# Separate semaphore for the first values, query stores on two queues, and the output bias added in three lots

## Chip, cores and metric

The kernel runs on one core of a Trainium2 chip. The metric is the device time of one execution in microseconds (us), from several executions of the same program.

## What is computed

Two layers over x of 8 batches x 512 positions x 256 features, with a context of the same shape. What matters here is the end of the first layer and the second one:

```
x = x + L0_xattn(layernorm(x), ctx, ctx, mask)       # one head of 256, softmax, layernorm
x = x + L0_ffn(layernorm(x))                         # quantised gate, up and down, 704 wide
# the second layer's attention: 16 heads of 16
Q = split_heads(layernorm(x) @ W_q.T + b_q)
K = split_heads(ctx @ W_k.T + b_k); V = split_heads(ctx @ W_v.T + b_v)
probs = softmax(Q @ K.T / sqrt(16))
x = x + merge_heads(probs @ V) @ W_o.T + b_o
# a gated recurrence over the 8 batches (state 512 x 256); its last state enters every row
x = x + L1_ffn(layernorm(x))
```

## The kernel before

The program runs in four phases, each a block of instruction streams that starts when every engine has ended the block ahead of it: `attend` (the first attention, and keys and values of the second), `ffn_up`, `ffn_down` and `heads`. The keys, queries and values of the second attention go through scratch memory in HBM (`k_scratch`, `q_scratch`, `v_scratch`), because they come back in another layout.

**The end of `ffn_down`.** Per batch and per half c of the features, TensorE projects the queries, ScalarE takes their high part (`q_high`, L1175), VectorE their low part (`q_low`, L1259), and SyncE issues two stores of 256 KB into `q_scratch`, one per part (L1139), after the low part is there. SyncE also loads the stacks of queries and keys of the first two groups (`EARLY = 2`) of batch 0 in this phase.

**`heads`.** Attention goes in groups of four heads, four groups to a batch, so 32 groups. A step (b, st) is one of 64 per batch; `timeline()` runs through them on every engine. In a step TensorE makes one transposed product of scores for the exponentials (L1875, `s2`) and one product of scores for the row maxima (L1884, `s1`) of the step 30 ahead (`LEAD`). So there is a lead-in of 30 steps ahead of (0, 0), in which only L1884 and filler products (`idle_products`, L1863) run. VectorE reduces each `s1` to minus the row maxima (L1648). At st = 1, 17, 33 and 49 it splits the 16 finished columns of maxima into a high and a low part (L1659, L1661; the first time it also copies the identity, L1657); each part adds one to `split_done`. TensorE turns these parts (the M jobs, L1907), ScalarE copies the turned rows (L1546), and SyncE copies them into two more rows of each query stack (`shift`, L1494, four copies, `shift_in`), which the L1875 products of that group need. ScalarE takes the exponentials (L1532). Every fourth step there is a burst of eight products of probabilities and values (L1896).

**Loads.** SyncE issues everything in program order: for group n the queries (L111, four transfers), the keys (L120 and L121, four) and the values (L1486, one), all on the semaphore `stack_in[g]`, 9 x 16 a group. The key stacks of groups 2 and 3 need rows of ones first, four memsets of GpSimd (`set_ones`, L104), and these wait until all query stores have landed, as the same memory held the queries. The load of group 3 stands behind `shift(0)`.

**The output bias.** `bo_row`, 128 x 256, is loaded by SyncE behind the loads of group 2 (L1504). GpSimd adds it to the eight batches of x in eight instructions of 128 x 1024 (L1785), behind its memsets. The first reader is VectorE at (1, 25) (`x_biased`).

Of the kernel before, what the change touches and what calls it, by code (L numbers as in the profile page):

```python
# [25 lines left out]
F32 = mybir.dt.float32  # L26
# [3 lines left out]
ALU = mybir.AluOpType  # L30
# [5 lines left out]
P = 128  # L36
B, S, D = 8, 512, 256
KC = D // P
# [1053 lines left out]
def ffn_down(m, sb):  # L1092
# [30 lines left out]
    def q1(b, part, c):  # L1123
# [3 lines left out]
        return h[:, KC * part + c, S:2 * S].bitcast(F32R)  # L1127

    with nc.Block() as block:
        @block.sync  # L1130
        def _(sp):
# [3 lines left out]
            for b in range(B):  # L1135
                for c in range(KC):
                    sp.wait_ge(s["q_lo"], KC * b + c + 1)
                    for part in range(2):
                        sp.dma_start(m["q_scr"][b, part, :, NH // KC * c:NH // KC * (c + 1)].rearrange("d h s -> h d s"),  # L1139
                                     q1(b, part, c).bitcast(F32)).then_inc(q1_out[b % 2], 16)  # L1140
                if 1 <= b <= EARLY:
                    sp.wait_ge(q1_out[0], 16 * 4)
                    load_queries(m, sp, 0, b - 1, m["q_st"][b - 1])

        @block.scalar
        def _(act):
# [23 lines left out]
            def q_high(b):  # L1170
                for c in range(KC):
                    act.wait_ge(s["q_full"], KC * b + c + 1)
                    if c == 0:
                        wait(act, q1_out[b % 2], 16 * 4 * (b // 2))
                    nc.scalar.activation(q1(b, 0, c), q_bank(c)[:, :], ACT.Identity,  # L1175
                                         bias=m["bq1"][:, c:c + 1]).then_inc(s["q_hi"], 1)

            nc.scalar.activation(h[:, 0:HALF, 0:S], h[:, 0:HALF, 0:S], ACT.Identity, bias=round_c[:, 0:1],
# [229 lines left out]
def heads(m, sb):  # L1408
# [22 lines left out]
    stats, mv, rs, var_eps = sb("stats", [P, ST, 6]), sb("mv", [P, ST, 2]), sb("rs", [P, ST]), sb("var_eps", [P, ST])  # L1431
    names = ("const_in", "bo_in", "x_biased", "shift_in", "split_done", "gated", "s2_full", "exp_done", "burst_done", "out_done",
             "s1_full", "max_done", "shared_full", "shared_hi", "shared_free", "half_full", "long_free",
# [38 lines left out]
    with nc.Block() as block:  # L1472
        @block.sync
        def _(sp):
# [8 lines left out]
            def load_values(b, g):  # L1483
                n = NG * b + g
                wait(sp, s["burst_done"], 4 * (n - 3))
                sp.dma_start(values[:, g, :, :], m["v_scr"][b:b + 1, g].rearrange("o (t p) w -> p (o t) w", p=P))\  # L1486
                    .then_inc(stack_in[g], 16)

            def shift(n):
                sp.wait_ge(s["shared_free"], done(SHARED_ORDER, M_JOBS[n]))  # L1490
                for j in range(2):
                    for r in range(2):
                        row, at = STRIP * j + TERM_ROWS + r, 4 * j + 2 * r
                        sp.dma_start(q_st[n % NG][row:row + 1, :, :].bitcast(F32), shift_rows[at:at + 2, :].bitcast(F32))\  # L1494
                            .then_inc(s["shift_in"], 16)

            for g in range(EARLY):
                load_values(0, g)
            for half in range(2):
                sp.wait_ge(m["q1_out"][half], 16 * 4 * (B // 2))  # L1500
            for g in range(EARLY, 3):
                load(0, g)
                load_values(0, g)
            sp.dma_start(bo_row, A["L1_xattn_b_o"].partition_broadcast(P)).then_inc(s["bo_in"], 16)  # L1504
            for n in range(NG * B):
# [265 lines left out]
        def _(pool):  # L1771
            steps = Chain(pool, s["pool"])
            for half in range(2):
                pool.wait_ge(m["q1_out"][half], 16 * 4 * (B // 2))
# [7 lines left out]

            pool.wait_ge(s["bo_in"], 16)
            for b in range(B):
                nc.gpsimd.tensor_tensor(x[:, b * ST:(b + 1) * ST, :], x[:, b * ST:(b + 1) * ST, :],  # L1785
                                        bo_row.unsqueeze(1).broadcast_to([P, ST, D]), ALU.add).then_inc(s["x_biased"], 1)
            for st, b in timeline():
# [30 lines left out]
        def _(pe):  # L1818
# [47 lines left out]
            for st, b in timeline():  # L1866
# [10 lines left out]
                if leads(st, b):  # L1877
                    ahead = st + LEAD
                    g, tile, head = ahead // 16 % NG, ahead % 16 // 4, head_of(ahead)
                    if ahead % 16 == 0:  # L1880
                        pe.wait_ge(stack_in[g], STACK_IN * (b + ahead // STEPS + 1))
                    wait(pe, s["max_done"], STEPS * b + ahead - 1)
# [3 lines left out]
                if st % 4 == BURST and 4 <= n - BURST <= STEPS * B:  # L1886
# [4 lines left out]
                    if kc == 0:  # L1891

                        group = (n - BURST - 4) // 16
                        wait(pe, s["out_done"], group)
                    for j in range(GH):
# [136 lines left out]
```

## Time and profile before

| | us |
|---|---|
| median of 3 executions | 1121.62 |
| lowest, highest | 1119.75, 1126.72 |
| the profiled execution | 1125.6 |
| its span in the trace | 1123.7 |
| busy in the span: PE, DVE, ACT, POOL | 956.6, 847.8, 673.8, 288.6 |

PE is TensorE's products, PEld its weight loads, DVE VectorE, ACT ScalarE, POOL GpSimd, SP SyncE; a q behind a name is the engine's queue of issues. `heads` begins at about 473 us of the span. Times of rows are microseconds from the start of the span, and the durations come from this one profiled execution.

### The profile page before, as it was taken

The numbers are of one execution on the slowest core, as the hardware profiler recorded it, in microseconds if no ns is written. First come the engines' busy times: TensorE is split into PE (matmuls) and PEld (weight loads), VectorE is DVE, ScalarE is ACT, GpSimd is POOL, SyncE is SP. The second block draws the span as 40 slices with busy tenths as digits, with TensorE's granted clock in tenths as the row PEclk, the third lists the DMA queues.
The fourth block names the chain that finished last, engine by engine and source line by source line (L and its number), as shares of the span: only waits on it lengthen the run. The fifth ranks groups of instructions, "written<-read, shape, count | busy, mean of one in ns | idle before, by whom it ended". The sixth has DMA issues, their size and how long they took to land.

```text
span 1123.7 us, 18904 instructions
## 1 busy us (share of the span) xinstructions
PE 956.6 (85%) x6603; PEld 613.1 (55%) x6610; DVE 847.8 (75%) x1722; ACT 673.8 (60%) x1152; POOL 288.6 (26%) x306
## 2 busy tenths in 40 slices
PE   5788999997377478497999999999999999999990
PEld 4677888886132255362444554555555555555660
DVE  4778889888699688586887687787878879684237
ACT  5555555664388687204665667666767677676423
POOL 4115454546323155151000110111102011020204
PEclk9899999999599689856998999999999999999995
DMA  8435333331011014521222212212122122110004
GB/s 275 127 100 173 120 112 104 108 102 34 19 38 28 28 42 138 161 69 31 73 61 52 62 45 71 56 52 69 53 55 68 47 62 65 43 36 2 1 6 149
DMA packets 76441, 82.52 MB, mean 73 GB/s; under 512 B 41152, under 2 KB 55360, under 8 KB 76352
## 3 DMA queue, kind: packets, MB, share of 16 engines
q1 hardware_dynamic: 75936, 81.23, 24.7%
q8 instruction: 52, 0.85, 0.3%
q14 instruction: 37, 0.30, 0.1%
q10 hardware_dynamic: 416, 0.13, 0.0%
HBM read 54.34 MB, written 26.48 MB: 72 GB/s over the span
## 4 chain that ended last, share of the span: by engine, by line
PE 45%; DVE 7%; ACT 2%; issue 1%; DMA 0%; POOL 0%; POOLq 0%; ACTq 0%; DVEq 0%
PE banks L1853 13%; PE banks L1875 10%; PE banks L1896 10%; PE banks L1884 3%; DVE heads_minus_max L1648 3%; PE banks L1943 2%; PE banks L1863 2%; ACT heads_prob L1532 2%; PE banks L1918 1%; PE banks L1912 1%; DVE xwo L1754 1%; PE banks L1907 1%; DVE heads_stats L1682 1%; DVE heads_max_parts L1659 1%; DMA heads_values<-v_scratch 0%
## 5 line engine op out<-in xcount | busy, mean ns | idle before, releaser
L1648 DVE TENSOR_REDUCE heads_minus_max<-banks 128x1 f32<-128x512 f32 x512 | 340.4, 687 | 116.3 <-PE banks L1884 111.1
L1532 ACT ACTIVATE heads_prob<-banks 128x512 f32<-128x512 f32 x512 | 296.1, 597 | 185.9 <-PE banks L1875 180.7
L1896 PE MATMUL banks<-heads_prob,heads_values 128*32 128x512 f32 x1024 | 140.1, 620 | 0.0
L1884 PE MATMUL banks<-k_stack,q_stack 48*128 48x512 f32 x256 | 113.8, 472 | 10.1 <-DMA heads_values<-v_scratch 9.7
L1884 PE MATMUL banks<-heads_k_stack,heads_q_stack 48*128 48x512 f32 x256 | 111.7, 461 | 8.6 <-DVE heads_minus_max L1648 8.5
L1875 PE MATMUL banks<-q_stack,k_stack 50*128 50x512 f32 x256 | 108.1, 446 | 1.7 <-ACT heads_prob L1532 1.6
L1875 PE MATMUL banks<-heads_q_stack,heads_k_stack 50*128 50x512 f32 x256 | 103.4, 435 | 5.3 <-ACT heads_prob L1532 4.7
L1794 POOL TENSOR_TENSOR heads_gate_i<-heads_gate_i,heads_gate_g 128x1024 f32<-128x1024 f32 x7 | 16.8, 2404 | 263.1 <-ACT heads_gate_g L1563 263.1
L1875 PEld LDWEIGHTS banks<-q_stack,k_stack 50*128 50x128 f32 x256 | 45.9, 189 | 64.5 <-ACT heads_prob L1532 43.8
L1875 PEld LDWEIGHTS banks<-heads_q_stack,heads_k_stack 50*128 50x128 f32 x256 | 45.6, 186 | 58.2 <-ACT heads_prob L1532 48.8
L1853 PE MATMUL banks<-heads_x_parts,weights 64*128 64x512 f32 x504 | 76.1, 403 | 0.4 <-ACT heads_gate_i L1563 0.4
L1853 PE MATMUL banks<-c_parts,weights 64*128 64x512 f32 x504 | 75.3, 397 | 0.0
L1884 PEld LDWEIGHTS banks<-k_stack,q_stack 48*128 48x128 f32 x256 | 49.5, 198 | 21.3 <-DMA heads_values<-v_scratch 10.1
L1066 PE MATMUL banks<-ffn_up_xqT,gate_up 128*128 128x512 bf16 (+1 forms) x185 | 46.4, 390 | 17.2 <-ACT ffn_up_xqT L945 10.7
L1780 POOL TENSOR_TENSOR c_parts<-heads_c,c_parts 128x512 fp32r<-128x512 f32 x16 | 21.0, 1317 | 153.8 <-ACT c_parts L1568 92.1
L1853 PEld LDWEIGHTS banks<-c_parts,weights 64*128 64x128 f32 x504 | 48.7, 185 | 15.2 <-issue 7.2
L750 PE MATMUL banks<-attend_v,attend_probT 128*128 128x256 f32 x384 | 54.1, 292 | 3.1 <-DVE attend_probT L604 3.0
L1884 PEld LDWEIGHTS banks<-heads_k_stack,heads_q_stack 48*128 48x128 f32 x256 | 46.3, 189 | 15.6 <-DVE heads_minus_max L1648 14.5
L1853 PEld LDWEIGHTS banks<-heads_x_parts,weights 64*128 64x128 f32 x504 | 47.7, 185 | 11.9 <-PE banks L1853 2.0
L750 PEld LDWEIGHTS banks<-attend_v,attend_probT 128*128 128x128 f32 x384 | 49.6, 194 | 4.2 <-DVE attend_probT L604 3.2
L750 PE MATMUL banks<-attend_k,attend_q 128*128 128x512 f32 x192 | 48.3, 394 | 2.5 <-DVE attend_q L584 1.7
L1863 PE MATMUL banks<-weights 64*128 64x512 f32 x142 | 43.9, 524 | 0.6 <-DVE x L1675 0.6
(293 smaller groups left out, 1981.9 us busy)
## 6 DMA issues: line engine op xcount, KB each, us to landing
mask_in<-in_mask SPq DMA_DIRECT2D x8, 1024.0 KB, 5.6
k_scratch<-attend_k SPq DMA_DIRECT2D x64, 128.0 KB
q_scratch<-h SPq DMA_DIRECT2D x32, 256.0 KB
v_scratch<-attend_v SPq DMA_DIRECT2D x32, 168.0 KB, 6.2
heads_values<-v_scratch SPq DMA_DIRECT2D x32, 168.0 KB
ctx_in<-in_ctxT SPq DMA_DIRECT2D x8, 512.0 KB, 6.5
x<-in_x SPq DMA_DIRECT2D x8, 512.0 KB, 6.5
k_stack<-k_scratch SPq DMA_DIRECT2D x32, 128.0 KB
```

The lines of the kernel that those rows point to most:

```text
L750: last = nc.tensor.matmul(to, stationary(a, k), moving(c, k), start=(n == 0), stop=(n == 3 * k_chunks - 1))
L1066: last = nc.tensor.matmul(bank[0:rows(i), :], w[:, k, i * P:i * P + rows(i)], xqT[:, k, :], start=(k == 0), stop=(k == KC - 1))
L1532: nc.scalar.activation(prob[:, kc % 2, head, :], s2[st % 2], ACT.Exp, scale=0.25).then_inc(s["exp_done"], 1)
L1648: nc.vector.tensor_reduce(minus_max[:, tile, head:head + 1], s1[st % 2], AX_X, ALU.max, negate=True).then_inc(s["max_done"], 1)
L1780: nc.gpsimd.tensor_tensor(c_parts[:, 1, c, :], c2[:, c, :], c_parts[:, 0, c, :].bitcast(F32), ALU.subtract).then_inc(s["state_lo"], 1)
L1794: steps.link(nc.gpsimd.tensor_tensor(gate["i"][:, :, :], gate["i"][:, :, :], gate["g"][:, :, :], ALU.mult))
L1853: last = nc.tensor.matmul(to, stationary[rows], moving[rows], start=(not second and i == 0), stop=(second and i == len(lists[c]) - 1))
L1863: nc.tensor.matmul(long_banks[j][:, :], W[WF][rows, 0, 0, 0:P], W[WI][rows, 0].rearrange("p k d -> p (k d)"), start=True, stop=True)
L1875: nc.tensor.matmul(s2[st % 2], k_st[g][at, slot, kc * P:(kc + 1) * P], q_st[g][at, slot, :], start=True, stop=True).then_inc(s["s2_full"], 1)
L1884: nc.tensor.matmul(s1[st % 2], q_st[g][at, slot, tile * P:(tile + 1) * P], k_st[g][at, slot, :], start=True, stop=True).then_inc(s["s1_ful ...
L1896: last = nc.tensor.matmul(out_bank[32 * j:32 * j + 32, :], values[:, g, kc, VW * j:VW * j + 32], prob[:, kc % 2, j, :], start=(kc == 0), s ...
L1943: last = nc.tensor.matmul(to, stationary[rows], moving[rows], start=(first and n == 0 and i == 0), stop=(last_terms and n == 1 and i == le ...
```

## The change

Three edits, at the seam between `ffn_down` and `heads` and in the first steps of `heads`.

1. The values of groups 0 and 1 of batch 0 signal a semaphore of their own, `early_values`. TensorE's wait ahead of a group's first L1884 asks for 16 less on the stacks of these two groups, and a new wait for both loads of values stands at the first burst.
2. In the last batch the stores of the high query part are issued by ScalarE, each behind its own cast, and SyncE issues only those of the low part.
3. The bias row is the first transfer that SyncE issues in `heads`. GpSimd adds it to batches 0 and 1 ahead of its wait for the query stores and of its memsets, to batches 2 to 4 once the first group's maxima are split (`split_done` 2), and to batches 5 to 7 once the second group's are (`split_done` 4).

```diff
+    def send_queries(eng, b, parts, c):
+        for part in parts:
+            eng.dma_start(m["q_scr"][b, part, :, NH // KC * c:NH // KC * (c + 1)].rearrange("d h s -> h d s"),
+                          q1(b, part, c).bitcast(F32)).then_inc(q1_out[b % 2], 16)
...
                     sp.wait_ge(s["q_lo"], KC * b + c + 1)
-                    for part in range(2):
-                        sp.dma_start(...)
+                    send_queries(sp, b, (1,) if b == B - 1 else (0, 1), c)
...
+                    if b == B - 1:
+                        act.wait_ge(s["q_hi"], KC * b + c + 1)
+                        send_queries(act, b, (0,), c)
...
             def load_values(b, g):
+                here = s["early_values"] if n < EARLY else stack_in[g]
                 sp.dma_start(values[:, g, :, :], ...)\
-                    .then_inc(stack_in[g], 16)
+                    .then_inc(here, 16)
...
+            sp.dma_start(bo_row, A["L1_xattn_b_o"].partition_broadcast(P)).then_inc(s["bo_in"], 16)
             for g in range(EARLY):
                 load_values(0, g)
...
-            sp.dma_start(bo_row, A["L1_xattn_b_o"].partition_broadcast(P)).then_inc(s["bo_in"], 16)
...
         def _(pool):
+            pool.wait_ge(s["bo_in"], 16)
+            add_bias(0, 2)
+            pool.wait_ge(s["x_biased"], 2)
             for half in range(2):
                 pool.wait_ge(m["q1_out"][half], 16 * 4 * (B // 2))
             set_ones(m, pool, [(g, k_st[g]) for g in range(EARLY, NG)])
...
-            pool.wait_ge(s["bo_in"], 16)
-            for b in range(B):
-                nc.gpsimd.tensor_tensor(...)
+            pool.wait_ge(s["split_done"], 2)
+            add_bias(2, 5)
+            pool.wait_ge(s["split_done"], 4)
+            add_bias(5, B)
...
-                        pe.wait_ge(stack_in[g], STACK_IN * (b + ahead // STEPS + 1))
+                        pe.wait_ge(stack_in[g], STACK_IN * (b + ahead // STEPS + 1) - 16 * (g < EARLY))
...
                         group = (n - BURST - 4) // 16
+                        if group == 0:
+                            pe.wait_ge(s["early_values"], 16 * EARLY)
                         wait(pe, s["out_done"], group)
```

`add_bias(first, end)` issues the same addition as before for each batch in its range.

## Rows read from the trace of the kernel before

**Rows 1.** Chain of waits, 472 to 540: start, duration, what, how many merged.

```profile
473.13 5.00 DMA heads_values<-v_scratch
...
478.17 0.79 PE banks L1884
...
505.22 5.89 DVE heads_max_parts L1659
...
513.55 1.86 PE banks L1896 x8
...
528.53 0.99 PE banks L1896 x8
...
538.82 1.00 PE banks L1896 x8
```

**Rows 2.** Waits grouped, 455 to 530: total us, times, longest.

```profile
PE banks L1884 <- DMA heads_values<-v_scratch: 9.7, 1, 9.7
```

**Rows 3.** Timeline of VectorE: start, us, engine, line, operation, operands, count, [idle before].

```profile
483.00 1.41 DVE L1648 TENSOR_REDUCE heads_minus_max<-banks 128x1 f32<-128x512 f32 x2 [0.16 <-PE banks L1884]
...
491.74 0.17 DVE L1659 CAST heads_max_parts<-heads_minus_max 128x16 fp32r<-128x16 f32 x1
...
501.90 3.29 DVE L1648 TENSOR_REDUCE heads_minus_max<-banks 128x1 f32<-128x512 f32 x5 [0.16 <-PE banks L1884]
```

**Rows 4.** Timeline of GpSimd.

```profile
477.16 3.95 POOL L104 MEMSET heads_k_stack<- 32x1024 f32 x4 [16.03 <-DMA q_scratch<-h]
492.47 18.59 POOL L1785 TENSOR_TENSOR x<-x,xwo 128x1024 f32<-128x1024 f32 x8 [11.36 <-DMA xwo<-in_L_xattn_b_o]
```

**Rows 5.** Stages: length, busy of each engine (count), granted clock, DMA share, GB/s.

```profile
468.50:472.00 3.50, 0.00 (x0) 0.00 (x0) 0.85 (x2) 0.69 (x1) 0.00 (x0) 0.98 0.52 188
472.00:478.00 6.00, 0.00 (x0) 0.00 (x0) 0.00 (x0) 1.28 (x1) 0.84 (x1) 0.50 0.63 202
478.00:502.50 24.50, 24.26 (x91) 15.30 (x91) 19.67 (x31) 0.59 (x1) 12.97 (x9) 0.50 0.24 62
502.50:506.00 3.50, 3.50 (x21) 1.98 (x18) 3.44 (x6) 2.18 (x4) 3.50 (x2) 0.99 0.47 118
...
512.00:526.50 14.50, 14.08 (x55) 5.14 (x57) 7.34 (x12) 5.62 (x10) 0.00 (x0) 0.50 0.02 2
526.50:540.00 13.50, 12.94 (x90) 5.92 (x88) 10.99 (x20) 9.64 (x18) 0.00 (x0) 1.00 0.28 74
```

**Rows 6.** Timelines of SyncE's issues, from three windows.

```profile
422.11 3.72 SPq L111 DMA_DIRECT2D q_stack<-q_scratch  x4
...
470.03 2.10 SPq L1139 DMA_DIRECT2D q_scratch<-h  x2
...
470.92 1.21 SPq L1139 DMA_DIRECT2D q_scratch<-h  x1
...
481.21 1.73 SPq L111 DMA_DIRECT2D heads_q_stack<-q_scratch  x4
...
485.75 0.51 SPq L1504 DMA_DIRECT2D xwo<-in_L_xattn_b_o  x1
495.79 2.46 SPq L1494 DMA_DIRECT2D q_stack<-heads_shift_rows  x4
...
498.73 2.07 SPq L111 DMA_DIRECT2D heads_q_stack<-q_scratch  x4
```

**Rows 7.** Timeline of ScalarE at the seam.

```profile
468.53 0.69 ACT L1175 ACTIVATE h<-banks,bq 128x512 fp32r<-128x512 f32 x1 [0.71 <-PE banks L1332]
472.88 1.28 ACT L1522 ACT_TABLE_LOAD   x1 [3.66 <-PEq L1129]
```

**Rows 8.** The end of the DMA traffic of group 3's load, by stages.

```profile
508.50:509.00 0.50, 0.00 (x0) 0.00 (x0) 0.50 (x1) 0.00 (x0) 0.50 (x2) 1.00 0.15 37
509.00:509.50 0.50, 0.00 (x0) 0.00 (x0) 0.50 (x1) 0.00 (x0) 0.50 (x1) 0.91 0.01 2
```

**Rows 9.** Timeline of TensorE, the first product of (0, 0).

```profile
503.25 0.40 PE L1875 MATMUL banks<-q_stack,k_stack 50*128 50x512 f32 x1
```

## Prediction before the run

> **What bounds the kernel now.** I read the chain of waits first, because nothing in the change touches the steady pace of the attention steps. It shows two places in this stretch where the set-ending chain is not a TensorE product. Entering the last phase it begins with a DMA, `heads_values<-v_scratch`, issued at 473.13 and taking 5.00 us, with TensorE's first score product at 478.17 right behind it [rows 1]. The grouped waits put 9.7 us of TensorE idleness on that DMA [rows 2]. The second place is a copy of 128x16 numbers on VectorE (L1659) that takes 5.89 us on the chain [rows 1]; the same copy took 0.17 us one group earlier [rows 3]. The timeline of GpSimd says why: eight bias additions run back to back from 492.47 for 18.59 us, to 511.06 [rows 4], and the long copy ends at 511.11 [rows 1]. The maxima (L1648) that VectorE ran beside the same additions kept their 0.66 us [rows 3], so it is this kind of instruction that is shut out, not VectorE as a whole. The Trainium skill ("SBUF — State Buffer", Who interferes with whom) says that copies, casts and DVE instructions with two SBUF inputs contend with GpSimd for one port pair that is locked for a whole instruction, and that tensor_reduce does not; the rows agree, with 5.89 against 0.17.
>
> Last I read the granted clock by stage, since both gaps are followed by slow products. It is 0.98 until 472, 0.50 (1.2 GHz) from there to 502.5, 0.99 (2.4 GHz) until the stall, and 0.50 again from 512 to 526.5 [rows 5].
>
> **Part 1, the values' own semaphore.** Removed: TensorE's wait for two loads of values. The stacked queries of group 0 were sent from 422.11 [rows 6], so what is late next is the phase's own start. ScalarE resumes there at 472.88 [rows 7], SyncE at 473.13 [rows 1]; I take 472.9 for TensorE. Gain: 478.17 - 472.9 = 5.3 us. The added wait for the values is at the first burst, (0,5), 35 steps on and over 25 us later, so it costs nothing; behind it would be queued all of TensorE's work.
>
> **Part 2, the last query stores on two queues.** The phase ends when SyncE has issued its last two stores: from 470.03, 2.10 us for both, the second 1.21 of it [rows 6]. One goes to ScalarE. If nothing else moves, the barrier comes 0.9 to 1.2 us earlier. Against it: ScalarE now issues a store between its two last casts. It ends the first at about 467.8 and starts the second at 468.53 [rows 7]; an issue of 0.9 to 1.2 us pushes that, and through VectorE's remainder SyncE's last store, by up to 0.6. Between 0.3 and 1.2 I take 0.8, so TensorE starts at 472.1 and parts 1 and 2 together give 6.1 us. The transfers themselves run at a DMA share of 0.52 before this point [rows 5] and I let them land when they did. The Trainium skill ("DMA: Bandwidth & Descriptors", Issuing engines are not separate DMA queues) states that a second issuing engine saves only issue time; no row here shows it, and by it the sum is as it stands.
>
> **Part 3, the bias row loaded first, and the additions in three lots.** The second split of maxima loses its 5.89 us for 0.18: gain 5.7 us, if no lot of additions lies over a split. An addition is 18.59/8 = 2.32 us [rows 4]. The new order on GpSimd is: wait for the bias row, two additions, four memsets, three additions after the first split, three after the second. I follow it:
> the row is issued at about 472.3. The values, issued at that place behind the same stores, took 5.0 us [rows 1]; the bias row itself took 6.7 in the trace (issued 485.75 [rows 6], first addition 492.47 [rows 4]). I take 5.0, as the nearer place: it lands at 477.3. Two additions, 4.65: 482.0. Four memsets, 3.95 us [rows 4]: 485.9. The first split was 491.74 - 478.17 = 13.6 us after the start [rows 1, 3], so now at 485.7, on the edge of the last memset. A memset is just under 1 us, so this costs 0 to 1; I take 0.3. Three additions then last to 493.2. The second split was 27.05 us after the start [rows 1], now 499.2: 6 us of room. The last lot ends at 506.6; the third split is 16 steps on, at about 513. The cover is those two margins; should either go, up to 5.7 us comes back.
>
> The queue moved past is SyncE's. The memsets gate the load of group 2, which was issued from 481.21 [rows 6] and is now issued from 486.0, 4.8 later, while its consumer comes 6.1 earlier. The load of group 3, alike in shape, was issued from 498.73 [rows 6], and its DMA traffic ended at 509.0 [rows 8]: 10.4 us. So group 2 lands at 496.4. Needed at (0,2), about 498.7. Behind that load stand the four small shift copies of group 0: 4.5 us of issue (481.21 to the bias row's 485.75), so they start at 490.5 and end issue at 493.0 by the 2.46 us of before [rows 6]. They land between 495 and, if they queue behind the keys, 496.4 or a little later. They are needed at (0,0): before at 503.25, 25.1 us after the start [rows 1, 9], now 497.2. Margin 0.8 us: no cost in my sum, up to 0.9 if the bias row takes its 6.7.
>
> **Part 4, the clock.** After the stall, bursts (0,5) to (0,17) took 528.53 - 513.55 = 14.98 us at 0.50 [rows 1, 5]; the next twelve steps, at 1.00, took 538.82 - 528.53 = 10.29 [rows 1]. Without the stall TensorE has no idle time before them, so up to 4.7 us more is gained, if the clock is up by (0,0), as it was before (up at 502.5, 24 us after the start, with the first product of (0,0) at 503.25 [rows 5, 9]). It is not sure: the lead-in's activity was the same for 24 us before it rose. So 0 to 4.7. A full-clock lead-in would be worth at most 30 x (0.787 - 0.658) = 3.9 us (VectorE's two maxima with their 0.16 us of idle, against five in 3.29 [rows 3]), but the shift copies cap it at the 0.8 us of margin.
>
> **Sum.** For the profiled execution: 1125.6 - 6.1 - 5.7 + 0.3 - 4.7 = 1109.4. The median of the three runs is 4 us lower than the profiled one. A spread of 7 us between them is of the size of these clock terms, so a median execution may not pay the whole 4.7 today; I take half of it, 2.35. 1121.6 - 6.1 - 5.7 + 0.3 - 2.35 = 1107.8.
>
> **Rivals.**
> *The clock stays low through (0,17).* For: it took 24 us to rise in the lead-in and 14.5 after the stall. Against: it was up just in time before. Gain 11.5 only, or 11.5 less what the median did not pay: 1110.1 to 1112.5. Chance 0.22.
> *GpSimd's chain becomes the bound.* The memsets and the load of group 2 now stand behind the bias row and two additions. It decides from a landing of the row at 478.1; each us beyond that delays (0,0) and (0,2) by one. At the 6.7 us of before: 0.9; with a collision of the memsets with the first split and one more us of queueing, 3: 1108.7 to 1111. Chance 0.15.
> *One large term does not come.* Either TensorE needs more than I think to start the phase, or a split still meets an addition. Without the 5.7 and what the clock brings with it: 1121.6 - 5.8 = 1115.8. Without the 5.3: 1113.1. Chance 0.10.
> *Slower.* One mechanism: the clock stays at 1.2 GHz not only to (0,17) but on through batch 0, whose filler is as thin as the lead-in's. A low step costs 4.7/12 = 0.39 us. From (0,17) to the end of the batch are 47 steps: 18.3 us, against 11.5 gained: 1128.4. It outweighs the gain from 30 low steps on. Against it: after the stall it rose inside this very stretch, and the rows after 526.5 are at 1.00 [rows 5]. Chance 0.03.
> The forecast itself has 0.50, with its own range of 1103.5 to 1111.
>
> **How the numbers follow.** A measurement here can tell about 1% from no change, 11.2 us; the line is at 1110.4. The forecast's half lies below it nearly whole (0.45), of the low clock case a third, of GpSimd's chain most, of the missing term nothing: 0.45 + 0.07 + 0.11 and a little for disturbances the other way, 0.65 faster, 0.32 the same, 0.03 slower. The range takes in the whole 4.7 and a bias row that lands two us early on one side (1121.6 - 20), and a missing large term on the other: 1101.5 to 1116.
>
> **What would show it.** Right: TensorE's first L1884 within 0.5 us of the phase's start; no wait of it on `heads_values`; both early L1659 under 0.3 us; the GpSimd additions in lots of 2, 3 and 3; (0,0) some 25 us after the start; the clock at 1.00 between (0,0) and (0,17). Wrong: TensorE waiting on `shift_rows`, or on `heads_k_stack` at (0,2); a long L1657 or L1659 beside a memset; ScalarE's last cast much later than 468.5; a barrier no earlier than 472.

## The result, and where the time went

The changed kernel takes **1113.56 us** (median of 6 executions, 1111.46 to 1116.32), the kernel before in the same comparison 1121.11 (6 executions, 1119.75 to 1126.72). The ratio is 0.9924, with a 95% interval of 0.9895 to 0.9953. So the change is faster by 0.8%, 7.6 us, where 13.8 were forecast. It lies in the range and on the "within 1%" side of the line at 1110.4, not on the forecast's side. The profiled executions took 1125.6 us before and 1116.32 after (span 1114.4), 9.3 us apart. All three parts of the change did their work; a new wait and a clock that gave less than hoped took part of the gain back.

These are marks of the two traces side by side, in us from the start of the span. They come from the chain of waits, but for two: the first product of (0, 0) before [rows 9], and the start after, which is a line of TensorE's timeline shown below. The last mark is a run of 24 products near the end, long after the lead-in of `heads`.

| mark | before | after | earlier by | of it in this stretch |
|---|---|---|---|---|
| TensorE starts `heads` | 478.17 | 472.46 | 5.71 | +5.71 |
| first product of (0, 0) | 503.25 | 500.91 | 2.34 | -3.37 |
| burst (0, 5) | 513.55 | 505.97 | 7.58 | +5.24 |
| burst (0, 17) | 528.53 | 519.12 | 9.41 | +1.83 |
| burst (0, 29) | 538.82 | 529.43 | 9.39 | -0.02 |
| 24 products of the end | 1092.43 | 1083.18 | 9.25 | -0.14 |

Nothing was lost or won behind (0, 17). The question is the second stretch, which should have been nearly neutral and cost 3.37, and the fourth, where up to 4.7 was hoped for and 1.83 came.

The chain of waits of the kernel after, 494 to 530 (start, duration, what, how many merged), answers to [rows 1]:

```profile
494.73 6.13 DMA q_stack<-heads_shift_rows
500.91 0.79 PE banks L1891
505.97 1.86 PE banks L1914 x8
...
519.12 0.99 PE banks L1914 x8
529.43 1.00 PE banks L1914 x8
```

Both links that [rows 1] showed are gone: no `heads_values<-v_scratch` of 5.00 us ahead of TensorE and no cast of 5.89. A new link stands there, the small shift copies of group 0, which land 6.13 us after the start of the last one's issue. The grouped waits of the kernel after, 455 to 530 (total us, times, longest), say the same:

```profile
POOL x L1783 <- DMA xwo<-in_L_xattn_b_o: 17.8, 1, 17.8
...
PE banks L1891 <- DMA q_stack<-heads_shift_rows: 3.9, 1, 3.9
...
PE banks L1900 <- PEq L1134: 3.4, 1, 3.4
```

The last line answers to [rows 2]: TensorE's wait of 9.7 us for values is now 3.4 us, and it ends with the barrier. The middle line is the new wait, 3.9 us at (0, 0). The first names its root: GpSimd waits for the bias row, in front of everything else it has to do. The timeline of GpSimd after, against [rows 4]:

```profile
479.46 4.70 POOL L1783 TENSOR_TENSOR x<-x,xwo 128x1024 f32<-128x1024 f32 x2 [17.80 <-DMA xwo<-in_L_xattn_b_o]
484.23 3.95 POOL L104 MEMSET heads_k_stack<- 32x1024 f32 x4
488.26 7.01 POOL L1783 TENSOR_TENSOR x<-x,xwo 128x1024 f32<-128x1024 f32 x3
503.81 7.01 POOL L1783 TENSOR_TENSOR x<-x,xwo 128x1024 f32<-128x1024 f32 x3 [8.54 <-DVE heads_max_parts L1668]
```

The memsets end at 488.2 instead of 481.1 before. SyncE's issues after, against [rows 6], follow them by less than 0.1 us:

```profile
472.43 0.37 SPq L1504 DMA_DIRECT2D xwo<-in_L_xattn_b_o  x1
...
488.27 1.73 SPq L111 DMA_DIRECT2D heads_q_stack<-q_scratch  x4
...
492.84 2.45 SPq L1501 DMA_DIRECT2D q_stack<-heads_shift_rows  x4
```

The bias row took 7.0 us from its issue (472.43) to the first addition (479.46). The load of group 2 starts at 488.27, and the shift copies are issued behind it, from 492.84 to 495.29.

VectorE's splits, against [rows 3]:

```profile
484.58 0.67 DVE L1664 CAST ident_r<-ident 128x128 fp32r<-128x128 f32 x1
484.72 0.55 DVE L1666 CAST heads_max_parts<-heads_minus_max 128x16 fp32r<-128x16 f32 x1
...
503.35 0.17 DVE L1666 CAST heads_max_parts<-heads_minus_max 128x16 fp32r<-128x16 f32 x1
```

The second split, 5.89 us before, takes 0.17. The first one met a memset and its two overlapping casts took 0.67 and 0.55 us. TensorE and ScalarE at the seam after, against [rows 7]:

```profile
472.46 0.62 PE L1900 MATMUL banks<-k_stack,q_stack 48*128 48x512 f32 x1 [3.44 <-PEq L1134]
...
468.38 1.18 ACTq L1131 DMA_DIRECT2D q_scratch<-h  x1
469.61 0.69 ACT L1178 ACTIVATE h<-banks,bq 128x512 fp32r<-128x512 f32 x1 [1.26 <-PE banks L1338]
470.33 0.59 ACTq L1131 DMA_DIRECT2D q_scratch<-h  x1
472.43 1.28 ACT L1529 ACT_TABLE_LOAD   x1 [2.13 <-PEq L1134]
```

VectorE takes the low part of the first half of the features at 467.85 before (first line) and at 468.38 after (second line):

```profile
467.85 0.75 DVE L1259 SCALAR_TENSOR_TENSOR h<-banks,bq,h 128x512 fp32r<-128x512 f32 x1 [2.49 <-ACT h L1175]
...
468.38 0.75 DVE L1265 SCALAR_TENSOR_TENSOR h<-banks,bq,h 128x512 fp32r<-128x512 f32 x1 [2.48 <-ACT h L1178]
```

So this execution runs 0.53 us late at this point; from there to the start of the phase it is 4.05 us against 5.03. Part 2 is worth 1.0 us at the barrier. What it does to the transfers is a matter of the experiments.

Last the clock, as in [rows 5] (length, busy of each engine with its count, granted clock, DMA share, GB/s):

```profile
472.00:479.50 7.50, 7.04 (x28) 4.61 (x29) 5.62 (x9) 1.28 (x1) 0.04 (x1) 0.54 0.64 183
479.50:486.00 6.50, 5.78 (x29) 2.59 (x27) 6.33 (x12) 0.00 (x0) 6.38 (x4) 1.00 0.02 4
486.00:500.90 14.90, 10.63 (x40) 6.59 (x40) 9.18 (x14) 0.59 (x1) 9.08 (x6) 0.62 0.43 100
500.90:513.50 12.60, 12.59 (x50) 5.78 (x52) 6.98 (x12) 6.22 (x11) 7.01 (x3) 0.50 0.13 37
513.50:524.00 10.50, 9.73 (x66) 4.36 (x66) 8.16 (x14) 7.47 (x14) 0.00 (x0) 1.00 0.28 72
```

TensorE runs at 2.4 GHz for 6.5 us of the lead-in, which it never did before, and falls back. The first 12.6 us from (0, 0) on are at 1.2 GHz. Hence (0, 5) to (0, 17) took 13.15 us: 14.98 before, 10.29 for twelve steps at full clock [rows 1].

### The profile page after: what moved, and what is told of

It reads as the page before. It is cut to its first block, busy times and chain, and to the rows that moved or that the text cites. A ratio compares the mean times of both kernels' runs of the same rounds, so it can differ in the third digit from the quotient of the medians.

```text
span 1114.4 us, 18906 instructions
## 1 busy us (share of the span) xinstructions
PE 952.3 (85%) x6603; PEld 610.7 (55%) x6610; DVE 841.7 (76%) x1722; ACT 673.8 (60%) x1152; POOL 288.8 (26%) x306
## 4 chain that ended last, share of the span: by engine, by line
PE 44%; DVE 7%; ACT 2%; issue 2%; POOL 1%; DMA 1%; SPq 1%; POOLq 0%; ACTq 0%; DVEq 0%
PE banks L1869 13%; PE banks L1891 10%; PE banks L1914 10%; PE banks L1900 3%; DVE heads_minus_max L1655 2%; PE banks L1961 2%; ACT heads_prob L1539 2%; PE banks L1936 1%; PE banks L1930 1%; DVE xwo L1761 1%; PE banks L1925 1%; DVE heads_stats L1689 1%; PE banks L1879 1%; DMA q_stack<-heads_shift_rows 1%; DVE heads_xn L1701 0%
```

## The experiments

They ran in three sets, each on a chip of its own beside the kernel before, whose median of 17 to 22 executions was 1121.69 (`e1` to `e4`), 1122.39 (`e5` to `e8`) and 1120.56 (`e9` to `e12`). I therefore don't read a difference under 2 us between sets. For every kernel the time of the profiled execution less the start of its burst (0, 17) is 594.7 to 597.2 us, so within 2.5 us the burst stands for the whole of that execution, and what an edit did can be looked for ahead of it.

| kernel | median | runs | ratio (95%) | wait at (0, 0) | (0, 0) | (0, 17) | profiled |
|---|---|---|---|---|---|---|---|
| before | | | | none | 503.25 | 528.53 | 1125.6 |
| the change | 1113.56 | 6 | 0.9924 (0.9895-0.9953) | 3.9 | 500.91 | 519.12 | 1116.32 |
| e1 part 1 alone | 1109.22 | 6 | 0.9893 (0.986-0.9926) | none | 496.98 | 519.26 | 1116.24 |
| e2 part 3 alone | 1114.03 | 6 | 0.9924 (0.9898-0.995) | none | 505.69 | 520.16 | 1116.04 |
| e3 three additions first | 1116.79 | 10 | 0.9947 (0.9921-0.9973) | 5.7 | 502.90 | 523.20 | 1117.94 |
| e4 memsets first | 1107.01 | 4 | 0.9873 (0.9832-0.9915) | 1.9 | 496.17 | 512.12 | 1106.83 |
| e5 part 1, lots late | 1106.40 | 5 | 0.9855 (0.9797-0.9914) | 1.0 | 495.77 | 515.38 | 1112.5 |
| e6 = e4 without part 2 | 1106.45 | 4 | 0.9864 (0.9805-0.9922) | none | 494.11 | 508.57 | 1104.56 |
| e7 filler in the wait | 1111.63 | 10 | 0.9899 (0.9871-0.9927) | 3.9 | 500.25 | 516.68 | 1111.51 |
| e8 = e4, shift on ScalarE | 1111.45 | 10 | 0.9916 (0.9887-0.9945) | 1.5 | 496.47 | 511.30 | 1106.04 |
| e9 keys in two transfers | 1109.37 | 7 | 0.9927 (0.989-0.9964) | 1.4 | 498.46 | 514.40 | 1109.37 |
| e10 = e6 and e9 | 1106.51 | 4 | 0.9887 (0.9837-0.9938) | none | 494.93 | 509.39 | 1104.98 |
| e11 parts 1 and 2 | 1114.75 | 10 | 0.9935 (0.9905-0.9965) | 1.5 | 496.96 | 520.02 | 1115.74 |
| e12 parts 1 and 3 | 1116.96 | 10 | 0.9959 (0.9926-0.9991) | 1.7 | 500.50 | 516.44 | 1111.35 |

**Each part alone.** `e1_part1_only` has the values' own semaphore and nothing else:

```diff
-                    .then_inc(stack_in[g], 16)
+                    .then_inc(s["early_values"] if n < EARLY else stack_in[g], 16)
...
-                        pe.wait_ge(stack_in[g], STACK_IN * (b + ahead // STEPS + 1))
+                        pe.wait_ge(stack_in[g], STACK_IN * (b + ahead // STEPS + 1) - 16 * (g < EARLY))
```

> Only the values' own semaphore; the stores, the bias row and the eight additions are as before. Theory A (the additions and the first groups' splits share a port, so the second split ends when the last addition does): TensorE starts the lead-in 5 us earlier, near 473, the second split comes near 500 and is shut out until the additions end near 511, so the copy L1659 lasts about 11 us and nothing is gained: 1121 us, 1119 to 1122.5. Rival (the early start is worth its 5 us by itself): 1116.

The expectation was missed. Its six executions took 1108.08, 1108.35, 1108.49, 1109.94, 1116.24 and 1116.41 us. I had expected the second split to wait out the additions, 11 us of them. The timeline of VectorE in the one profiled (1116.24) shows something else:

```profile
498.93 0.87 DVE L1659 CAST heads_max_parts<-heads_minus_max 128x16 fp32r<-128x16 f32 x1
499.83 2.27 DVE L1661 TENSOR_TENSOR heads_max_parts<-heads_minus_max,heads_max_parts 128x16 fp32r<-128x16 f32 x1
```

and that of GpSimd:

```profile
492.72 18.63 POOL L1785 TENSOR_TENSOR x<-x,xwo 128x1024 f32<-128x1024 f32 x8 [11.33 <-DMA xwo<-in_L_xattn_b_o]
```

An addition is 18.63/8 = 2.33 us, so they end at 499.71, 502.04 and so on. The cast ends at 499.80, the subtraction at 502.10: each got in at the end of one addition. Before, the cast lay over two and a half of them [rows 1, 4]. So the same collision cost 2.8 us over the 0.35 of an undisturbed pair here and 5.7 there. The first part's whole effect on the start came (472.89), and the shift copies, issued at their old place in the order, were no wait at (0, 0), at 496.98.

`e2_part3_only` is the change without its first two parts:

```diff
-                here = s["early_values"] if n < EARLY else stack_in[g]
+                here = stack_in[g]
...
-                    send_queries(sp, b, (1,) if b == B - 1 else (0, 1), c)
+                    send_queries(sp, b, (0, 1), c)
```

> Only the bias row first and the additions in three lots; the values share the stacks' semaphore and SyncE issues all stores. Theory A: the 5.9 us split and the low clock behind it go (5.7 and 2.4 to 4.7 us), while the lead-in starts near 478 as before, so that the shift copies are there in time and there is no new wait at (0,0): 1112.5 us, 1110.5 to 1114, as fast as the whole change. Rival (the parts add up, the start is worth 6 us of the 7.6): 1119.

At the upper end of what was expected: 1114.03. TensorE starts at 480.68, 2.5 us later than before: 1.3 of them because the phase began later in this execution (first issue of SyncE at 474.45 against 473.13), the rest because the values still gate it and now stand behind the bias row. The load of group 2 is issued from 488.87, but as the lead-in begins 8.2 us later than in the change, the shift copies are there at (0, 0). The later split takes 0.17 us. The clock stands at 1.00 from 504.3, and (0, 5) to (0, 17) took 10.17 us. So part 3 by itself has what the split and the clock behind it were worth, and no new wait at (0, 0); the wait needs the earlier start of parts 1 and 2 beside it.

**Is it GpSimd's order?** If the wait at (0, 0) comes through bias row, additions, memsets and load, it must grow with an addition more ahead of the memsets and shrink with none. `e3_three_first`:

```diff
-            add_bias(0, 2)
-            pool.wait_ge(s["x_biased"], 2)
+            add_bias(0, 3)
+            pool.wait_ge(s["x_biased"], 3)
...
-            add_bias(2, 5)
+            add_bias(3, 5)
```

> The whole change with three additions instead of two ahead of the memsets (then lots of 2 and 3). Theory B (the shift copies of group 0, and so (0,0), wait for GpSimd's additions and memsets): everything on that chain is 2.35 us later, TensorE's wait on the shift copies grows from 3.9 to about 6.3 us: 1116 us, 1114.5 to 1117.5. Rival C (the copies are late because of the DMA queues, and the missing part of the forecast is clock only): no change, 1113.6, wait of 3.9 us.

Borne out: 1116.79, and TensorE's timeline has 5.65 us of waiting where the change has 3.9:

```profile
502.90 0.79 PE L1891 MATMUL banks<-q_stack,k_stack 50*128 50x512 f32 x1 [5.65 <-DMA q_stack<-heads_shift_rows]
```

`e4_memsets_first` makes the memsets ahead of everything on GpSimd and adds in lots of 3, 3 and 2 behind the first three splits; the bias row and the other parts stay as in the change:

```diff
-            pool.wait_ge(s["bo_in"], 16)
-            add_bias(0, 2)
-            pool.wait_ge(s["x_biased"], 2)
...
             set_ones(m, pool, [(g, k_st[g]) for g in range(EARLY, NG)])
-            pool.wait_ge(s["split_done"], 2)
-            add_bias(2, 5)
-            pool.wait_ge(s["split_done"], 4)
-            add_bias(5, B)
+            pool.wait_ge(s["bo_in"], 16)
+            pool.wait_ge(s["split_done"], 2)
+            add_bias(0, 3)
+            pool.wait_ge(s["split_done"], 4)
+            add_bias(3, 6)
+            pool.wait_ge(s["split_done"], 6)
+            add_bias(6, B)
```

> The whole change, but GpSimd makes its memsets first, as before the change, and adds the bias in lots of 3, 3 and 2 after the first, second and third split. Theory B: the memsets run near 477.5 to 481.5, the load of group 2 is issued 7 us earlier, the shift copies are issued from about 489 when their rows are ready, and TensorE's wait of 3.9 us at (0,0) falls under 1 us; 4 us gained, and up to 4.7 more if the clock then stays up: 1108 us, 1105 to 1110.5. Rival C: as the changed kernel, 1113.6.

Borne out in the time: 1107.01, 6.5 us under the change's median, its ratio 0.9873 against 0.9924 (the two intervals overlap at their ends). The wait at (0, 0) is 1.94 us, more than expected. Its timeline of GpSimd begins with the memsets:

```profile
479.48 3.95 POOL L104 MEMSET heads_k_stack<- 32x1024 f32 x4 [18.21 <-DMA q_scratch<-h]
```

and that of TensorE has the first product of (0, 0):

```profile
496.17 0.50 PE L1891 MATMUL banks<-q_stack,k_stack 50*128 50x512 f32 x1 [1.94 <-DMA q_stack<-heads_shift_rows]
```

The memsets begin when the last query stores have landed, 479.48, and (0, 0) comes 4.7 us earlier than in the change. The clock is down from 497.0 to 503.9 only. Together e3 and e4 show the cause of the wait: GpSimd's order, with the bias row at its head. The chain has one length wherever it decides: from the end of the memsets to (0, 0) it is 12.7 us in the change, 12.9 in e3 and 12.7 in e4 (and 12.9 in e7, 12.7 in e12, below); it is 13.5 to 13.9 in e5, e8 and e11, where another issue stands in it.

**Can part 1 do without the rest?** `e5_lots_late` is part 1 and the bias row at its old place, with the additions in lots of 3, 3 and 2 after the second, third and fourth split:

```diff
             for b in range(B):
+                if b in (0, 3, 6):
+                    pool.wait_ge(s["split_done"], 4 + 2 * (b // 3))
                 nc.gpsimd.tensor_tensor(
```

> Part 1 alone, and the additions in lots of 3, 3 and 2 behind the second, third and fourth split; memsets, bias row and stores as before the change. Theory D (with the start 5 us earlier, all that is left of the old stall is two waits of the splits for one addition each, 0.87 and 2.27 us, and a clock that falls behind them in some executions): no long split, (0,0) about 24 us after the start and no wait on the shift copies, and the two kinds of executions of part 1 alone (1108.3 and 1116.3) become one: 1106 us, 1103.5 to 1108.5. Rival (the two kinds come from elsewhere, such as the lead-in's clock): still two kinds, median 1108 to 1110.

Executions of 1104.89, 1105.7, 1106.4, 1106.84 and 1112.5: the median is as expected; that there would be one kind of execution and no wait on the shift copies was missed. The profiled one is the 1112.5. Nothing long stands on its splits; TensorE waited 1.0 us at (0, 0), at 495.77, and its granted clock was 0.53 from 496 to 514. So an execution some 6 us longer needs no long split; what this one shows in its place is the short wait and a low clock behind (0, 0).

**Part 2.** `e6_memsets_first_sp` is e4 with both query stores on SyncE:

```diff
-                    send_queries(sp, b, (1,) if b == B - 1 else (0, 1), c)
+                    send_queries(sp, b, (0, 1), c)
```

> The memsets-first kernel with all last stores on SyncE again. Theory E (the second queue ends the phase 1.0 us earlier and does nothing else): start 1.0 us later against the last query remainders, 1108 us. Rival F (stores on two queues land later, which is why GpSimd waited 11.6 us after the seventh batch's end instead of 9.3 to 9.8): the memsets begin 2 us earlier, the wait of 1.9 us at (0,0) goes, 1106 us.

1106.45 against e4's 1107.01: part 2 gives nothing that can be told on top of this order. The traces differ, and in the way of the rival F of the expectation: without part 2 the memsets begin 2.3 us earlier, and the wait of 1.94 us at (0, 0) is gone. GpSimd in e6:

```profile
477.17 3.96 POOL L104 MEMSET heads_k_stack<- 32x1024 f32 x4 [16.15 <-DMA q_scratch<-h]
```

The same holds over all the kernels whose memsets wait for the query stores alone. With part 2 they begin at 479.48 (e4), 478.56 (e8) and 479.16 (e11), without it at 477.16 (before), 477.43 (e1), 478.31 (e5), 477.17 (e6) and 476.76 (e10). The bias row, where it is the first transfer of the phase, took 5.8 to 7.8 us to land with part 2 (7.0 in the change; e3, e4, e7, e8, e9) and 4.6 (e6), 4.7 (e10), 4.8 (e12) and 5.6 (e2) without it. So part 2 ends the phase 1.0 us earlier, and the stores, and what stands behind them, land later. These are single executions of each kernel, and why the landings move is not shown.

The profiled execution of e6 (1104.56) is the fastest one profiled. Stages and clock of it:

```profile
472.00:479.00 7.00, 6.30 (x25) 4.21 (x26) 4.84 (x7) 1.28 (x1) 1.78 (x2) 0.51 0.63 192
479.00:494.00 15.00, 14.22 (x72) 6.98 (x71) 14.50 (x25) 0.59 (x1) 9.03 (x6) 1.00 0.35 90
494.00:508.50 14.50, 13.18 (x82) 5.92 (x79) 11.97 (x21) 10.06 (x19) 7.04 (x3) 1.00 0.21 50
```

This is what the sum of the forecast had hoped for and more: no wait at (0, 0), full clock from 479 on, (0, 0) 21.4 us after the start (472.69) instead of 25.1, and (0, 5) to (0, 17) in 10.17 us.

Two more kernels of the last set ask for the sign of part 2. `e11_parts_1_2` is the change without part 3, `e12_no_part2` the change without part 2 (its diff is that of e6, on the changed kernel):

```diff
-                    for part in range(2):
-                        sp.dma_start(m["q_scr"][b, part, ...], q1(b, part, c)...)
+                    send_queries(sp, b, (1,) if b == B - 1 else (0, 1), c)
...
+                    if b == B - 1:
+                        act.wait_ge(s["q_hi"], KC * b + c + 1)
+                        send_queries(act, b, (0,), c)
```

> Parts 1 and 2 without part 3: bias row and eight additions as before the change. If part 2 is worth the 1.0 us by which the phase ends earlier: 1108.2 us against 1109.2 of part 1 alone, with the same two kinds of executions (near 1107.5 and 1115.5), as the splits still meet the additions. Rival (part 2 is worth nothing, since the shift copies or the clock take it): 1109 to 1110.

> The whole change with all last stores on SyncE. The bias row, and so GpSimd's chain and (0,0), hang on transfers that stand behind the stores; the chain, not the phase's start, sets (0,0). Theory B: taking part 2 away changes nothing, 1113.6 us, 1112 to 1115. Rival (the earlier barrier is worth 1 us): 1114.6 or more.

Both missed. By medians, all from different sets, part 2 made part 1 5.5 us slower (1109.22 to 1114.75), made parts 1 and 3 3.4 us faster (1116.96 to 1113.56), and did nothing to the order of e6 (1106.45 to 1107.01). The intervals of the ratios overlap in each pair, so none of the three is certain. In the trace of e11 the memsets began at 479.16 and the first TensorE wait on the shift copies was 1.52 us; the second split took 1.54 and 2.27 us and the clock was low from 497 to 518. In that of e12 (the 1111.35, at the lower end of 1110.46 to 1118.81) the wait was 1.73 and the clock low from 501.6 to 508.9. Its SyncE issued the bias row 1.8 us later than in the change (474.26 against 472.43), yet the row landed no later (first addition at 479.10 against 479.46), and (0, 0) came at 500.50 against 500.91: there the time of (0, 0) did not depend on the start of the phase, as theory B had it, though the median missed. So part 2's 1.0 us at the barrier is seen, and the later landings behind it too, but neither in a median. In the profiled executions the differences of (0, 17) come with the length of the low clock behind (0, 0). Which sign part 2 has in the time of the kernel is not settled.

**Is it the idle time that takes the clock?** `e7_fill_wait` puts twelve pairs of filler products ahead of the wait at (0, 0):

```diff
+                    if (b, st) == (0, 0):
+                        idle_products(12)
                     if st % 16 == 0:
                         pe.wait_ge(s["shift_in"]
```

> The whole change with twelve more pairs of filler products ahead of TensorE's wait for the shift copies at (0,0), about 3 us of them inside the wait of 3.9. Theory G (the idle time brings the clock down, and the low clock to (0,17) costs up to 4.7 us): the clock stays at 1.00 past (0,0), bursts (0,5) to (0,17) take under 12 us instead of 13.2, 1111 us. Rival (filler of this kind doesn't hold the clock, as it fell in the lead-in at 486 with TensorE busy): no gain, 1113.6 to 1115.

The time came out as expected, 1111.63, but that is 1.9 us under the change, in another set, and by itself says nothing. The reason is borne out only in part. The stages of it around the wait:

```profile
486.00:498.00 12.00, 10.23 (x64) 5.98 (x61) 7.74 (x13) 0.59 (x1) 8.34 (x5) 1.00 0.43 107
498.00:500.20 2.20, 0.00 (x0) 0.00 (x0) 0.00 (x0) 0.00 (x0) 0.00 (x0) 0.63 0.42 99
500.20:509.00 8.80, 8.75 (x34) 4.62 (x34) 5.34 (x10) 4.54 (x8) 5.85 (x3) 0.51 0.17 51
```

TensorE still stood still for 3.94 us, as the filler was over before the copies landed. The clock was 1.00 ahead of this wait, fell in it, and stayed low for 8.6 us from (0, 0) on instead of the 12.7 of the change; (0, 5) to (0, 17) took 11.4 us. That the clock can be held up through the wait isn't shown.

**What holds the shift copies?** In the change they landed 5.6 us after the end of their issue (495.29 to 500.86), although all four together carry 16 KB. Two explanations: they stand in SyncE's queue behind the keys, or the DMA engines are still at the keys. `e8_memsets_shift_act` is e4 with the four copies issued by ScalarE behind its own copy of the rows:

```diff
             def shift(n):
+                if n == 0:
+                    return
...
+                        if job[1] == 0:
+                            act.wait_ge(s["shared_free"], done(SHARED_ORDER, M_JOBS[0]))
+                            for j in range(2):
+                                for r in range(2):
+                                    row, at = STRIP * j + TERM_ROWS + r, 4 * j + 2 * r
+                                    act.dma_start(q_st[0][row:row + 1, :, :].bitcast(F32), ...).then_inc(s["shift_in"], 16)
```

> The memsets-first kernel with the four shift copies of group 0 issued by ScalarE behind its own copy of the rows. They were issued from 488.27 by SyncE and landed 5.4 us after the last issue, when small transfers took 2.1. Theory H (they stand behind the keys of group 2 in SyncE's rings): on ScalarE's rings they land by 494 and the wait of 1.9 us at (0,0) goes: 1105 us. Rival (they wait for the DMA engines themselves, whichever ring): wait and time as before, 1107.

The expectation was missed: 1111.45, 4.4 us over e4 (another set; the intervals of the ratios overlap), and still a wait of 1.52 us at (0, 0) in the profiled execution, which was the fastest of ten. ScalarE had issued the copies by 491.63 and they landed at about 496.4, 4.8 us later. A queue of their own doesn't speed them up. (SyncE was free to issue group 3's load earlier, from 487.7, which puts more traffic beside them.)

`e9_keys_spread` is the change with each load of doubled keys cut into two transfers, each with the 16 rows outermost:

```diff
-        sp.dma_start(rows[0], k[0].unsqueeze(0).broadcast_to([2, DH, GH // 2 * S])).then_inc(m["stack_in"][g], 16)
+        for copy in range(2):
+            sp.dma_start(rows[0][DH * copy:DH * (copy + 1)], k[0]).then_inc(m["stack_in"][g], 16)
...
-STACK_IN = 9 * 16
+STACK_IN = 11 * 16
```

> The whole change with each doubled load of keys (one transfer with the copies as its outer dimension, whose tail ran at a DMA share of 0.12) split into two transfers of 16 rows. GpSimd's chain stays. Theory I (the shift copies landed 6.1 us after their issue because they stand behind those slow tails): TensorE's wait at (0,0) falls from 3.9 to under 1.5 us, although SyncE issues them 0.9 us later: 1110.5 us, 1109 to 1112. Rival (it is the number of transfers ahead of them, not their tails): wait of 4 to 5 us, 1114 to 1115.

Borne out: 1109.37, and 1.36 us of waiting instead of 3.9. TensorE's timeline:

```profile
498.46 0.50 PE L1892 MATMUL banks<-q_stack,k_stack 50*128 50x512 f32 x1 [1.36 <-DMA q_stack<-heads_shift_rows]
```

Of the DMA issues of the same kernel, 480 to 502, the one that stands right behind the shift copies (transfer, KB each, median us to landing):

```profile
heads_bias_c<-in_L_ffn_in_c SPq DMA_DIRECT2D x1, 1.0 KB, 2.1
```

The same issue in the kernel after:

```profile
heads_bias_c<-in_L_ffn_in_c SPq DMA_DIRECT2D x1, 1.0 KB, 5.8
```

The shift copies were issued 2 us later than in the change, from 494.80 to 497.29, and landed at 498.4, 1.2 us after. The rival of the expectation, the number of transfers ahead, is excluded, as e9 has more of them. So it is the doubled keys that hold small transfers close behind them. How close matters: with the doubled loads as they were, this 1 KB transfer took 5.7 to 6.4 us in the change, e3, e4, e7, e11 and e12, where it was issued 4.1 to 4.6 us after the last doubled load; 4.6 in e5, at 6.0 us; and 2.1 in e6, e1 and before, at 6.7, 7.3 and 14.1 us. In e9 it was issued about 4 us after that load and took 2.1. The median went down by 4.2 us against the change, but the ratio of 0.9927 is no lower than the change's 0.9924: what the shorter wait is worth in the time of the kernel is not shown. The Trainium skill ("DMA: Bandwidth & Descriptors", Rules for kernel authors) states that an outermost dimension smaller than 16, such as a leading broadcast of a few copies, confines a transfer to as many DMA engines; by that the doubled loads use two of sixteen. The same page (Why a DMA increments its semaphore by 16 and not by 1) says that such transfers take the lowest-numbered engines, so that the shift copies, two rows each, would share these two whichever engine issues them. The outcome of e8 and e9 agrees, and so does the DMA share of 0.12 from 489 to 492 in the trace of before, the end of the loads of group 2 and of the bias row, which is about what two engines of sixteen would give; which DMA engines a transfer used no row here shows.

`e10_spread_memsets` joins e9 to e6:

> The same split of the key loads on the memsets-first kernel with all stores on SyncE (1106.45). That kernel showed no wait at (0,0) in its profile, so Theory I gives at most what executions with a wait lose: 1105.5 us, 1104 to 1107. Rival (the extra issues delay the loads of all groups): 1107 or more.

1106.51, with no wait at (0, 0): no gain over e6's 1106.45, where none was left to remove.

## Why the prediction was half right

**Parts 1 and 2, the start.** A gain of 6.1 us was expected and 5.71 came in the profiled execution, 6.2 with the 0.53 us by which it ran late ahead of the seam. The barrier came 1.0 us earlier for the expected 0.8, and the cast behind the store of ScalarE was late by about half a us, as bounded. TensorE did not wait for the values at the first burst.

**Part 3, the splits.** Expected were 5.7 gained and 0.3 lost; the second split is 0.17 us, and the first met a memset, with 0.67 and 0.55 us for its casts. The lots lay clear of the splits, as the margins said.

**Part 3, SyncE's queue: this step failed.** It put the bias row's landing at 5.0 us, the shift copies' landing between 495 and 496.4, and concluded a "margin 0.8 us: no cost in my sum". Three sizes in it were off:
- The bias row took 7.0 us, above the 6.7 that the trace of before had for this very transfer. I had taken the values' 5.0 as the nearer place. In the kernels without part 2 that was about right (4.6 to 4.8 in e6, e10 and e12, 5.6 in e2); the prediction had part 2 save issue time and "let them land when they did", and with part 2 the row took 5.8 to 7.8. So GpSimd was 2.2 us late throughout (memsets done at 488.2 for 485.9), and SyncE with it (the end of the copies' issue at 495.3 for 493.0).
- The copies took 5.6 us from there, where I had allowed 3.4: 2.2 more. The bound for them was the 10.4 us of the load of group 3; here they landed 12.6 us after the load of group 2 was first issued.
- These 4.5 us less the 0.8 of margin make 3.7; TensorE stood still for 3.95.

It is the second rival, GpSimd's chain as the bound, whose condition was right (a landing beyond 478.1; it was 479.46) and whose price of 0.9 to 3 was too low. Experiments e3 and e4 show the chain, e9 shows the copies' part of it.

**Part 4, the clock.** Of 4.7 us hoped for in (0, 5) to (0, 17), 1.83 came, and 0.46 was lost in (0, 0) to (0, 5), which took 5.06 us for the 4.6 that are left of 10.30 without the long split. I had named two cases apart, a low clock and a late GpSimd. In the profiled execution they came one with the other. The clock was already down once from 486.3 in the lead-in, up at 497, and fell again at the end of the wait. That the wait caused this fall is likely and not shown: in e5's profiled execution the clock went the same way after a wait of 1.0 us, in e1's it held through (0, 0) and fell after 3.0 us without a TensorE product beside the second split, and in e6, with neither, it stayed up. In e7, with filler ahead of the wait, the clock fell all the same.

**The account.** The profiled sum had 16.2 us of gain (1125.6 - 1109.4), 9.3 came. The missing 6.9 are 0.4 at the start, 3.1 in the lead-in (3.37 lost for 0.3), and 0.5 and 2.9 with the clock, ahead of (0, 5) and behind it. That the median, 1113.56, still lies in the range is partly luck: its upper side was there for a large term that does not come, and every large term of the splits and the start came. What happened is two rivals at once, the late chain and the low clock, and the median lies above the bands that either had alone (to 1111 and to 1112.5).

The first edit alone has 12.5 us by medians (1121.69 to 1109.22). Its interval overlaps that of the whole change, so it isn't shown to be better. What beats the whole change by the most is another order on GpSimd: memsets, then additions in lots behind the splits, at 1106.4 to 1107.0 in e4, e5 (where the bias row keeps its old place) and e6, 14.7 to 16.0 us faster than before by medians.

## What to carry to other kernels

When a wait is taken out at the head of a phase, everything that hung behind a fixed event (here a landing in HBM) must be followed down every queue to its consumer, with each landing at the longest time that the trace has for that transfer: a margin below 1 us there can be a wait. A second issuing queue is priced by its landings too, and not by the issue time alone. Work that gates loads goes first on its engine; work with a far deadline goes behind it and keeps off the moments at which another engine needs the shared port. And a small transfer on the critical path should not be issued close behind one whose outer dimension is 2.

## What the runs showed of the hardware

- **How long a VectorE instruction waits beside back-to-back GpSimd additions varies.** A cast took 5.89 us over two and a half additions before; cast and subtraction took 0.87 and 2.27 in e1, 1.54 and 2.27 in e11, always to the end of an addition. Memsets of GpSimd do it too, at a smaller price: 0.55 and 0.67 us in the change, 0.95 and 1.08 in e9. In e3 the first split met an addition, and its cast took 2.32. The Trainium skill ("SBUF — State Buffer", Who interferes with whom) has the loser wait for the whole instruction. If the loser always got in at the next seam between two additions, a collision would cost an instruction here at most one addition, 2.33 us; e1, e11 and e3 agree with that, and the 5.89 of before does not; what decides at a seam is open.
- **The executions of one kernel fall into groups 6 to 8 us apart** with the same instructions: 1108.1 to 1109.9 and 1116.2 to 1116.4 in e1, 1104.9 to 1106.8 and 1112.5 in e5. The profiled ones differ in the granted clock in the 20 us behind (0, 0). For the others only the mean granted clock of the whole execution is known; it goes the same way (0.937 and 0.940 in the two long ones of e1, 0.943 to 0.953 in the four short; 0.945 in the long one of e5, 0.946 to 0.954 in the others). Where in those executions it is lost is not shown.
- **The granted clock rose at very different times under the same lead-in work:** 24 us after its start before, 23.6 in e2 (480.68 to 504.3), 20.7 in e12, 11 in e4, 7 in the change and 6 in e6. The idle time of TensorE ahead of the lead-in does not account for it: 9.7 and 10.0 us in the first two, but 4.4 in e12 and 4.3 in e6, 3.4 in e4 and in the change. The cause is open.
- **A store issued by ScalarE took its queue 1.18 us the first time and 0.59 the second** (the change, last batch).
- **Landings were later with a second issuing queue.** With the last query stores on two queues the bias row behind them landed 5.8 to 7.8 us after its issue, in six traces, and with all on SyncE after 4.6 to 5.6, in four.
